# A decoder layer on eight cores: every eighth turn's low halves of the probabilities are subtracted on VectorE instead of POOL

## The chip, the cores and the metric

The kernel runs on eight NeuronCores of one Trainium2 chip, on two dies of four cores each. The cores do not talk to each other: each takes two of the sixteen batches and a copy of all weights. The metric is the device time, in microseconds, of the slowest core.

Each core has five engines that run their own instruction streams in order and wait for each other by semaphores: TensorE (PE, matrix products, and PEld, the loading of its weights), VectorE (DVE), ScalarE (ACT), GpSimd (POOL) and SyncE (SP, which here only issues transfers). SBUF is the working memory of 128 partitions, PSUM holds what TensorE writes.

## The reference

Per batch (256 tokens of 512 channels) there is a differential self-attention with 16 heads, a cross-attention with 16 heads over 256 channels, and a gated feed-forward block with ternary weights. After each of the three, the input is added and the sum is normalised over its channels. Cut to what is computed:

```python
# 1: differential self-attention, 16 heads, two maps of head size 16 per head
p1 = softmax(q1 @ k1.T * 16**-0.5);  p2 = softmax(q2 @ k2.T * 16**-0.5)
attn = p1 @ v - lambda_full * (p2 @ v)
attn = attn * rsqrt(mean(attn**2, -1) + 1e-5) * subln_weight * (1 - lambda_init)
x = layernorm(x + attn @ Wo.T)
# 2: cross-attention; x and ctx are read as (256 channels, 512 columns)
q, k, v = Wq @ x + bq, Wk @ ctx + bk, Wv @ ctx + bv
x = layernorm(x + (Wo @ (softmax(q.T @ k * SCALE) @ v) + bo))
# 3: feed-forward, weights rounded to -s, 0, +s with s = mean(|W|)
x = layernorm(x + (silu(x @ wu.T) * (x @ wg.T)) @ wd.T)
```

## The kernel before, in words

**Halves.** Products are made in 16-bit numbers. To keep accuracy, an operand is split into a high half, a 16-bit copy, and a low half, the difference between the 32-bit value and that copy. TensorE then multiplies both halves.

**Turns.** The two attentions are cut into 96 turns (`TURNS`), each of 1024 columns of 128 partitions: 16 turns for batch 0 and 16 for batch 1 in the first attention (turns 0 to 31), then 32 and 32 in the second (turns 32 to 95). A turn is named `(b, st, c)`: batch, attention 1 or 2, chunk. One turn goes through five steps:

- `S`, two halves: TensorE multiplies into PSUM (`ps_s`, L714 and L719), ScalarE takes the exponential (L917) into a slot of `prob32`, 32-bit, a ring of six slots (`N32`). The high half of a probability, `prob_hi`, is no copy: it is the upper 16 bits of each 32-bit word, read as bf16 with a step of two.
- `SUB`: POOL subtracts (L981): `prob_lo` = `prob32` minus `prob_hi`, 128x1024, into a ring of four f16 slots (`NPL`). It waits for the turn's exponentials and until TensorE has read the slot four turns earlier. All three tiles lie in `area_prob`.
- `AV`: TensorE multiplies both halves with the values into `ps_v` (L750), 16 products of each half per turn. It waits for the exponentials, for the `SUB` and for the earlier sums to be copied out.
- `AVE`: ScalarE copies `ps_v` to `sums` (L926).
- after every 4 turns of attention 1 the steps `R1`, `R1M`, `R1B` and `R1N` on VectorE: reciprocals, the difference of the two maps, the mean squares (L1199), then POOL raises them to the power -1/2 (`R1B`, L990), then VectorE scales the heads with it (`R1N`, L1204). After every 16 turns of attention 2 there is `R2` (L1214, L1215, L1219).

**Maxima.** Beside this run the row maxima for later turns: TensorE makes the scores once more (`A`, L692 and L697) into a ring of three PSUM banks (`ps_a`), VectorE reduces each to a maximum (`mcol`, L1156 and L1159), and `T` (L704, L1167, L1169) turns a group's maxima round; SP carries them into the rows from which `S` is computed. They run three groups ahead of the turns.

**Other work.** Between the turns TensorE makes the projections of the next stage (L619), transposes (L768) and, from about turn 70 on, the feed-forward of batch 0 (L792, L808). Each has VectorE work behind it: low halves (L1068, L1089, L1138, L1259), sums and normalisations (L1229, L1023 to L1026, L1238) and the gates (L1252, L1254). Two of POOL's other steps are small powers for the normalisations (L994, L999).

**What sets the order.** Every step has a due time, counted in turns (`TIMES`), and every engine adds a shift for each kind of step (`LAG`). Each engine's program is the list of its steps sorted by the sum (`ORDER`). An engine never overtakes: a step whose wait is open holds everything behind it on that engine.

Of the kernel before, what the change touches and what calls it, by code (L numbers as in the profile page):

```python
# [18 lines left out]
ALU, ACT, AX = mybir.AluOpType, mybir.ActivationFunctionType, mybir.AxisListType  # L19
# [28 lines left out]
N32, NPL = 6, 4  # L48
# [10 lines left out]
TURNS = [(b, st, c) for b, st in PHASES for c in range(CHUNKS[st])]  # L59
# [24 lines left out]
    "FTP step": 1.56,  # L84
}
LAG = {
# [185 lines left out]
def keys(eng, *kinds):  # L272
    return [s for s in ORDER[eng] if s[0] in kinds]
# [37 lines left out]
def turn(s):  # L311
    return TURNS.index(s[1:])


class Signal:


# [9 lines left out]
def decoder_kernel(nc, xT, x, ctx_in, wa, wx, w_ffn, sub_w, lam_in, b_qk, b_v, b_o, out):  # L327
    ctx = ExitStack()
    with ctx:
# [3 lines left out]
        def sem(name):  # L333
            return ctx.enter_context(nc.semaphore(name))
# [9 lines left out]
        prob32 = [area_prob[:, i * CHUNK:(i + 1) * CHUNK] for i in range(N32)]  # L344
        prob_hi = [prob32[i].bitcast(bf16)[:, 1:2 * CHUNK:2] for i in range(N32)]
        halves = area_prob[:, N32 * CHUNK:8192].bitcast(f16)
        prob_lo = [halves[:, i * CHUNK:(i + 1) * CHUNK] for i in range(NPL)]
# [123 lines left out]
        ctx_lo = Signal(sem("ctx_lo"), keys("dve", "V2L", "K2L"))  # L471
        value_done = Signal(sem("value_done"), keys("dve", "V2", "K2", "Q2"))
        y_done = Signal(sem("y_done"), keys("dve", "LN1", "LN2"))
        prob_lo_done = Signal(sem("prob_lo_done"), keys("pool", "SUB"))
        max_hi = Signal(sem("max_hi"), keys("dve", "T"))
        ms_done = Signal(sem("ms_done"), keys("dve", "R1B"))
        rms_done = Signal(sem("rms_done"), keys("pool", "R1B"))
# [133 lines left out]
        def _(pe):  # L611
# [19 lines left out]
            def step(s):  # L631
# [90 lines left out]
                elif kind == "AV":  # L722
# [11 lines left out]
                            pe.wait_ge(ctx_lo.sem, ctx_lo.at(("V2L", b, 1)))  # L734
                            pe.wait_ge(v_ones.sem, v_ones.at(("VONES", b)))
                    pe.wait_ge(exp_done.sem, exp_done.at(("S", b, st, c, 1)))
                    pe.wait_ge(prob_lo_done.sem, prob_lo_done.at(("SUB", b, st, c)))
                    halves_of = (prob_hi[turn(s) % N32], prob_lo[turn(s) % NPL])
                    start = first
                    for j in range(2):  # L740
# [217 lines left out]
        def _(pool):  # L958
# [14 lines left out]

            def step(s):
                kind = s[0]
                if kind == "SUB":
                    t = turn(s)
                    pool.wait_ge(exp_done.sem, exp_done.at(("S", *s[1:], 1)))
                    if t >= NPL:
                        pool.wait_ge(av_full.sem, av_full.at(("AV", *TURNS[t - NPL])))  # L980
                    pool.tensor_tensor(prob_lo[t % NPL], prob32[t % N32], prob_hi[t % N32], ALU.subtract)\  # L981
                        .then_inc(prob_lo_done.sem, 1)
                elif kind == "VONES":
                    b = s[1]
                    last = ("AV", b, 1, CHUNKS[1] - 1)
                    pool.wait_ge(av_full.sem, av_full.at(last))
                    pool.memset(v2[b][:, :, 32:33], 1.0).then_inc(v_ones.sem, 1)
                elif kind == "R1B":
                    pool.wait_ge(ms_done.sem, ms_done.at(s))
                    pool.tensor_tensor(rrms[:, s[2] % 2, :], msq[:, :], neg_half, ALU.pow).then_inc(rms_done.sem, 1)  # L990
                elif kind in ("LN1S", "LN2S"):
                    tb = s[2]
                    pool.wait_ge(var_done.sem, var_done.at(s))
                    pool.tensor_tensor(rstd[:, 0, tb:tb + 1], var[:, 0, tb:tb + 1], neg_half[:, 0:1], ALU.pow)\  # L994
                        .then_inc(rstd_done.sem, 1)
                elif kind == "FV":
                    tb = s[2]
                    pool.wait_ge(fvar_done.sem, fvar_done.at(s))
                    pool.tensor_tensor(rstd[:, 1, tb:tb + 1], var[:, 1, tb:tb + 1], neg_half[:, 0:1], ALU.pow)\  # L999
                        .then_inc(frstd_done.sem, 1)  # L1000
# [6 lines left out]
        def _(dve):  # L1007
# [96 lines left out]
            def step(s):  # L1104
                kind = s[0]
                if kind in LOW:
                    low_half(kind[:-1], s)
                elif kind == "W":
                    i = s[1]
                    if i == W_X:  # L1110
# [218 lines left out]
```

## Time and profile before

| what | before |
| --- | --- |
| runs | 476.58, 485.15 and 499.32 us, median 485.15 |
| profiled execution | 478.24 us, span of the slowest core 476.2 us (all cores 471.3 to 476.2) |
| busy in the span | PE 397.5, DVE 308.1, ACT 250.1, POOL 214.3 us |
| `SUB` on POOL (L981) | 96 of them, 184.8 us in all |
| mean granted TensorE clock | 0.784 on the slowest core |

Instants are microseconds from the span's start on the slowest core. A row of the timeline shows start, length, engine, line, operation, tiles and shapes, and, in square brackets, how long the engine stood idle before it and what ended that. Rows of several instructions of one line that follow each other are merged, with their count. `ps_s`, `ps_a`, `ps_v` and `ps_f` are PSUM tiles, all others lie in SBUF. Attention 1 lasts until about 207 us, attention 2 until 413 us, and from 338 us on TensorE mainly makes the feed-forward.

### The profile page before, as it was taken

How to read it: one execution, taken by the hardware profiler on the slowest of the kernel's cores; microseconds unless marked ns; L12 is line 12 of the kernel's file. 1: busy time of each engine (PE TensorE's matmuls, PEld its weight loads, DVE VectorE, ACT ScalarE, POOL GpSimd, SP SyncE). 2: the span in 40 equal slices, each digit the busy share in tenths (PEclk: the TensorE clock that was granted, in tenths of full speed). 3: DMA queues.
4: the chain of work that ended last, by engine and by line, in shares of the span. 5: the costliest groups of instructions: out<-in, count | busy, mean ns of one | idle time of the engine just before them, and what ended most of it. 6: DMA issues, size and time to landing. Idle time of an engine off the chain costs nothing.

```text
span 476.2 us, 8364 instructions; the slowest of 8 cores (471.3 to 476.2 us)
## 1 busy us (share of the span) xinstructions
PE 397.5 (83%) x3226; PEld 213.1 (45%) x3226; DVE 308.1 (65%) x570; ACT 250.1 (53%) x437; POOL 214.3 (45%) x131
## 2 busy tenths in 40 slices
PE   0965399788978669697699889988999989989995
PEld 0731157444454332242235333333566665548852
DVE  1539657478477979776776766577568854365642
ACT  3424059567373572283367688874686465314410
POOL 7000335754562664247246666872645558500000
PEclk9995579789579675555967855557699999999999
DMA  8786346745724250631113462371100000000001
GB/s 214 209 201 140 89 178 179 204 169 79 257 77 149 38 119 22 95 90 46 39 46 90 57 189 90 77 167 46 45 2 2 2 2 1 2 22 24 1 1 44
DMA packets 18567, 41.74 MB, mean 88 GB/s; under 512 B 3424, under 2 KB 9696, under 8 KB 18144
## 3 DMA queue, kind: packets, MB, share of 16 engines
q1 hardware_dynamic: 18528, 41.20, 33.4%
q8 instruction: 26, 0.43, 0.4%
q14 instruction: 13, 0.11, 0.1%
HBM read 33.72 MB, written 1.05 MB: 73 GB/s over the span
## 4 chain that ended last, share of the span: by engine, by line
PE 54%; DVE 20%; issue 8%; DMA 7%; ACT 5%; POOL 3%; SPq 3%; POOLq 0%; DVEq 0%; ACTq 0%
PE ps_f L619 10%; PE ps_f L792 7%; PE ps_a L697 7%; PE ps_v L750 6%; PE ps_s L719 6%; DVE mcol L1156 3%; PE ps_a L808 3%; PE ps_s L792 3%; PE ps_a L792 3%; DVE mcol L1159 3%; DMA area_ops<-qk_h 2%; PE ps_s L619 2%; SPq L587 2%; PE ps_a L692 2%; DMA area_ops<-mrow 2%
## 5 line engine op out<-in xcount | busy, mean ns | idle before, releaser
L981 POOL TENSOR_TENSOR area_prob<-area_prob 128x1024 f16<-128x1024 f32 x96 | 184.8, 1935 | 107.8 <-ACT area_prob L917 106.6
L917 ACT ACTIVATE area_prob<-ps_s 128x512 f32<-128x512 f32 x192 | 108.1, 601 | 34.6 <-PE ps_s L719 18.8
L1159 DVE TENSOR_REDUCE mcol<-ps_a 128x1 f32<-128x512 f32 x128 | 84.5, 685 | 25.1 <-PE ps_a L697 24.3
L697 PE MATMUL ps_a<-area_ops 48*128 48x512 f16 x128 | 65.8, 535 | 8.8 <-DVE mcol L1159 5.9
L750 PEld LDWEIGHTS ps_v<-values,area_prob 128*128 128x128 bf16 (+1 forms) x1536 | 54.5, 104 | 41.4 <-issue 22.6
L750 PE MATMUL ps_v<-values,area_prob 128*128 128x33 f16 (+1 forms) x1536 | 63.5, 193 | 6.1 <-ACT sums L926 5.9
L719 PE MATMUL ps_s<-area_ops 50*128 50x512 f16 x128 | 59.3, 492 | 4.6 <-ACT area_prob L917 2.6
L1156 DVE TENSOR_REDUCE mcol<-ps_a 128x2 f32<-128x512 f32 x64 | 42.6, 686 | 20.6 <-PE ps_a L692 20.2
L692 PE MATMUL ps_a<-area_ops 48*128 48x256 f16 x128 | 29.9, 334 | 15.5 <-DVE mcol L1156 8.9
L990 POOL TENSOR_TENSOR rrms<-msq,small 128x8 f32<-128x8 f32 x8 | 13.5, 1692 | 50.3 <-DVE msq L1199 46.2
L792 PE MATMUL ps_f<-fx_l,w 128*128 128x256 f16 x144 | 33.9, 281 | 0.0
L792 PE MATMUL ps_f<-fx_h,w 128*128 128x256 f16 x144 | 33.9, 280 | 0.0
L714 PE MATMUL ps_s<-area_ops 50*128 50x256 f16 x128 | 26.5, 317 | 6.2 <-DMA area_ops<-mrow 6.1
L926 ACT ACTIVATE sums<-ps_v 128x260 f32<-128x260 f32 (+1 forms) x48 | 19.0, 396 | 23.6 <-PE ps_v L750 23.6
L838 ACT ACTIVATE area_act<-area_act 128x1024 f32<-128x1024 f32 x24 | 25.7, 1070 | 9.7 <-DMA area_act<-in_w_ffn 9.7
L849 ACT ACTIVATE area_act<-area_act,small 128x1024 f32<-128x1024 f32 x24 | 27.6, 1150 | 1.8 <-DVE small L1131 1.8
L697 PEld LDWEIGHTS ps_a<-area_ops 48*128 48x128 f16 x128 | 13.9, 109 | 32.2 <-DVE mcol L1159 16.1
L856 ACT ACTIVATE w<-area_act,round_col 128x1024 fp8e4<-128x1024 f32 x24 | 27.7, 1155 | 0.0
L999 POOL TENSOR_TENSOR rstd<-var,small 128x1 f32<-128x1 f32 x4 | 2.2, 540 | 49.3 <-DVE var L1026 49.3
L692 PEld LDWEIGHTS ps_a<-area_ops 48*128 48x128 f16 x128 | 10.4, 106 | 29.6 <-DVE mcol L1156 17.3
L719 PEld LDWEIGHTS ps_s<-area_ops 50*128 50x128 f16 x128 | 12.1, 104 | 21.9 <-issue 10.7
L994 POOL TENSOR_TENSOR rstd<-var,small 128x1 f32<-128x1 f32 x8 | 5.4, 676 | 35.1 <-DVE var L1026 35.1
(197 smaller groups left out, 694.4 us busy)
## 6 DMA issues: line engine op xcount, KB each, us to landing
area_act<-in_w_ffn SPq DMA_DIRECT2D x48, 512.0 KB, 4.6
area_ops<-qk_h SPq DMA_DIRECT2D x32, 128.0 KB, 4.6
area_prob<-in_wa SPq DMA_DIRECT2D x4, 512.0 KB, 9.5
area_ops<-qk_l SPq DMA_DIRECT2D x16, 128.0 KB, 5.0
hid<-in_xT SPq DMA_DIRECT2D x2, 512.0 KB, 5.4
area_prob<-in_wa SPq DMA_DIRECT2D x1, 1024.0 KB, 13.4
area_act<-in_wx SPq DMA_DIRECT2D x1, 1024.0 KB, 14.4
hid<-in_ctx_in SPq DMA_DIRECT2D x2, 512.0 KB, 5.2
```

Source lines behind the costliest of these rows:

```text
L619: last = pe.matmul(dst, a, c, start=k == 0 and j == 0, stop=k == n - 1 and j == 2)
L692: last = pe.matmul(bank_a(s)[:, tb * T:(tb + 1) * T], q_op[0:ROWS_A, i * T + tb * P:i * T + tb * P + P], k_op[0:ROWS_A, i * T:(i + 1) * T] ...
L697: last = pe.matmul(bank_a(s), q_op[0:ROWS_A, i * P:(i + 1) * P], k_op[0:ROWS_A, h * D:(h + 1) * D], start=True, stop=True)
L719: last = pe.matmul(bank(s), k_op[0:ROWS_B, h * D + kb * P:h * D + kb * P + P], q_op[0:ROWS_B, h * D:(h + 1) * D], start=True, stop=True)
L750: last = pe.matmul(ps_v[:, r * width:(r + 1) * width], part[:, col:col + P], rhs, start=start, stop=True, skip_group_check=True)
L792: last = pe.matmul(bank(s)[:, w * T:(w + 1) * T], w8[:, w, k * E + e * P:k * E + e * P + P], half[:, k * T:(k + 1) * T], start=k == 0 and ...
L849: act.activation(w_stage[n % STAGES], w_stage[n % STAGES], ACT.Copy, scale=inv_sc[:, w:w + 1], bias=ROUND)\
L856: act.activation(w8[:, w, piece * WCOLS:(piece + 1) * WCOLS], w_stage[n % STAGES], ACT.Sign, bias=round_col[:, 0:1], saturate=False).then_ ...
L917: act.activation(prob32[t % N32][:, half * BANK:(half + 1) * BANK], bank(s), ACT.Exp, scale=SCALE)\
L981: pool.tensor_tensor(prob_lo[t % NPL], prob32[t % N32], prob_hi[t % N32], ALU.subtract)\
L1156: dve.tensor_reduce(mcol[:, g % NG, 2 * n:2 * n + 2], bank_a(s).rearrange("p (t k) -> p t k", t=TB), AX.X, ALU.max).then_inc(a_free.sem, 1)
L1159: dve.tensor_reduce(mcol[:, g % NG, n:n + 1], bank_a(s), AX.X, ALU.max).then_inc(a_free.sem, 1)
```

## The change

A list names twelve of the 96 turns, 3, 11, 19 and so on to 91. Their `SUB` is left out of POOL's program and put into VectorE's, with the same operands and the same two waits. There it stands where `TIMES` and VectorE's shift for `SUB` (0.86 turns) place it. The semaphore that tells TensorE of a finished `SUB` is split in two, one for each engine, and `AV` waits on the one of its turn's engine. Nothing else moves: the programs of TensorE, ScalarE and SP keep their order.

```diff
+SUB_ON_DVE = [3, 11, 19, 27, 35, 43, 51, 59, 67, 75, 83, 91]
...
+def sub_by(s):
+
+    return "dve" if turn(s) in SUB_ON_DVE else "pool"
...
-        prob_lo_done = Signal(sem("prob_lo_done"), keys("pool", "SUB"))
+        prob_lo_done = {e: Signal(sem(f"prob_lo_done_{e}"), [s for s in keys(e, "SUB") if sub_by(s) == e])
+                        for e in ("pool", "dve")}
...
-                    pe.wait_ge(prob_lo_done.sem, prob_lo_done.at(("SUB", b, st, c)))
+                    lows = prob_lo_done[sub_by(s)]
+                    pe.wait_ge(lows.sem, lows.at(("SUB", b, st, c)))
...
-                if kind == "SUB":
+                if kind == "SUB" and sub_by(s) == "pool":
...
+                elif kind == "SUB" and sub_by(s) == "dve":
+                    t = turn(s)
+                    dve.wait_ge(exp_done.sem, exp_done.at(("S", *s[1:], 1)))
+                    if t >= NPL:
+                        dve.wait_ge(av_full.sem, av_full.at(("AV", *TURNS[t - NPL])))
+                    dve.tensor_tensor(prob_lo[t % NPL], prob32[t % N32], prob_hi[t % N32], ALU.subtract)\
+                        .then_inc(prob_lo_done["dve"].sem, 1)
```

The lines of the changed kernel lie up to 15 further down, so its rows carry other numbers: `SUB` is L989 on POOL and L1121 on VectorE, the maxima L1171 and L1174, `T` L1182 and L1184, `R1N` L1219, the power L998, `R2` L1229 to L1234, the first low half of the values L1153.

VectorE around turn 19, in attention 1 of batch 1, before: the end of a mean square (L1198, L1199), maxima and `T`, the scaling `R1N` (L1204), a step of the values (L1138) and a low half of the transposed heads (L1089).

```order
L1199 TENSOR_SCALAR msq<-msq 128x8
L1156 TENSOR_REDUCE mcol<-ps_a 128x2
L1167 TENSOR_SCALAR mrow<-ps_a 8x128
L1169 SCALAR_TENSOR_TENSOR mrow<-ps_a,mrow 8x128
L1156 TENSOR_REDUCE mcol<-ps_a 128x2 x3
L1204 TENSOR_TENSOR area_act<-area_act,rrms 128x2x128
L1138 SCALAR_TENSOR_TENSOR area_act<-ps_f,bv_row 128x512
L1089 TENSOR_TENSOR act_l<-ps_f,act_h 128x512
```

The same piece of the changed kernel:

```order
L1214 TENSOR_SCALAR msq<-msq 128x8
L1171 TENSOR_REDUCE mcol<-ps_a 128x2
L1182 TENSOR_SCALAR mrow<-ps_a 8x128
L1184 SCALAR_TENSOR_TENSOR mrow<-ps_a,mrow 8x128
L1171 TENSOR_REDUCE mcol<-ps_a 128x2 x2
L1121 TENSOR_TENSOR area_prob<-area_prob 128x1024
L1171 TENSOR_REDUCE mcol<-ps_a 128x2
L1219 TENSOR_TENSOR area_act<-area_act,rrms 128x2x128
L1153 SCALAR_TENSOR_TENSOR area_act<-ps_f,bv_row 128x512
L1097 TENSOR_TENSOR act_l<-ps_f,act_h 128x512
```

The subtraction stands between the second and the third maximum, ahead of the scaling and of the step of the values.

POOL at the same place before: four `SUB`, the power for the mean squares, one `SUB` (turn 19), a memset of ones, three more.

```order
L981 TENSOR_TENSOR area_prob<-area_prob 128x1024 x4
L990 TENSOR_TENSOR rrms<-msq,small 128x8
L981 TENSOR_TENSOR area_prob<-area_prob 128x1024
L987 MEMSET values 128x64
L981 TENSOR_TENSOR area_prob<-area_prob 128x1024 x3
```

And in the changed kernel:

```order
L989 TENSOR_TENSOR area_prob<-area_prob 128x1024 x4
L998 TENSOR_TENSOR rrms<-msq,small 128x8
L995 MEMSET values 128x64
L989 TENSOR_TENSOR area_prob<-area_prob 128x1024 x3
L1002 TENSOR_TENSOR rstd<-var,small 128x1 x2
```

The `SUB` behind the power is gone, so the next one (turn 20) follows the power at once.

VectorE around turn 67, at the close of batch 0's second attention, before: `R2` (L1219 is its last step), maxima, a low half, and the sum and statistics of the normalisation.

```order
L1219 TENSOR_TENSOR area_act<-area_act,rec 128x4x128
L1159 TENSOR_REDUCE mcol<-ps_a 128x1 x2
L1089 TENSOR_TENSOR act_l<-ps_f,act_h 128x512
L1159 TENSOR_REDUCE mcol<-ps_a 128x1 x2
L1229 SCALAR_TENSOR_TENSOR area_act<-ps_f,area_act 128x512
L1159 TENSOR_REDUCE mcol<-ps_a 128x1
L1023 BN_STATS stats<-area_act 128x6
```

And in the changed kernel:

```order
L1234 TENSOR_TENSOR area_act<-area_act,rec 128x4x128
L1174 TENSOR_REDUCE mcol<-ps_a 128x1 x2
L1097 TENSOR_TENSOR act_l<-ps_f,act_h 128x512
L1174 TENSOR_REDUCE mcol<-ps_a 128x1 x2
L1244 SCALAR_TENSOR_TENSOR area_act<-ps_f,area_act 128x512
L1121 TENSOR_TENSOR area_prob<-area_prob 128x1024
L1174 TENSOR_REDUCE mcol<-ps_a 128x1
L1031 BN_STATS stats<-area_act 128x6
```

Here the subtraction stands behind the sum and ahead of a maximum and the statistics.

## Rows read from the trace of the kernel before

**Rows 1.** The page's chain that ended last, share of the span by engine

```profile
PE 54%; DVE 20%; issue 8%; DMA 7%; ACT 5%; POOL 3%; SPq 3%; POOLq 0%; DVEq 0%; ACTq 0%
```

**Rows 2.** The view of line L981: ns shortest/median/longest, and who waited

```profile
L981 POOL TENSOR_TENSOR area_prob<-area_prob x96: 1887/1892/2870, 46.9 to 409.9; 128x1024 f16<-128x1024 f32 x96
...
who waited for it (us, times):
busy tenths in 40 slices 0000334643541354146146666871645558500000
```

**Rows 3.** The views of lines L1204 and L1057, on VectorE, two SBUF operands each

```profile
L1204 DVE TENSOR_TENSOR area_act<-area_act,rrms x8: 409/892/2105, 85.3 to 218.0; 128x256 f32<-128x256 f32 x8
...
L1057 DVE TENSOR_TENSOR fx_l<-hid,fx_h x2: 1225/2086/2947, 9.5 to 49.7; 128x1024 f16<-128x1024 f32 x2
```

**Rows 4.** Timeline around turn 3, POOL and VectorE

```profile
71.06 1.89 POOL L981 TENSOR_TENSOR area_prob<-area_prob 128x1024 f16<-128x1024 f32 x1 [3.62 <-ACT area_prob L917]
...
75.38 0.69 DVE L1156 TENSOR_REDUCE mcol<-ps_a 128x2 f32<-128x512 f32 x1 [2.17 <-PE ps_a L692]
```

**Rows 5.** Timeline around turn 11, POOL, VectorE and TensorE

```profile
102.02 3.92 POOL L981 TENSOR_TENSOR area_prob<-area_prob 128x1024 f16<-128x1024 f32 x2
...
105.52 0.69 DVE L1068 SCALAR_TENSOR_TENSOR values<-ps_f,values 128x512 f16<-128x512 f32 x1
...
106.26 0.66 PE L768 MATMUL ps_f<-ident,area_act 128*128 128x128 f32 x4
```

**Rows 6.** Timeline around turn 19, POOL, VectorE and TensorE

```profile
136.88 1.90 POOL L981 TENSOR_TENSOR area_prob<-area_prob 128x1024 f16<-128x1024 f32 x1
...
140.07 0.69 DVE L1138 SCALAR_TENSOR_TENSOR area_act<-ps_f,bv_row 128x512 f32<-128x512 f32 x1 [1.02 <-issue]
...
141.13 0.66 PE L768 MATMUL ps_f<-ident,area_act 128*128 128x128 f32 x4
```

**Rows 7.** Timeline around turn 27, POOL, VectorE and TensorE

```profile
174.69 1.64 POOL L990 TENSOR_TENSOR rrms<-msq,small 128x8 f32<-128x8 f32 x1 [4.10 <-DVE msq L1199]
...
174.83 0.15 DVE L1128 TENSOR_TENSOR small<-small 128x1 f32<-128x1 f32 x1
...
176.37 2.10 DVE L1204 TENSOR_TENSOR area_act<-area_act,rrms 128x256 f32<-128x256 f32 x1 [0.80 <-POOL rrms L990]
...
179.13 2.40 PE L697 MATMUL ps_a<-area_ops 48*128 48x512 f16 x4 [2.92 <-DVE mcol L1159]
```

**Rows 8.** Timeline around turn 35, VectorE and TensorE

```profile
217.97 1.52 DVE L1204 TENSOR_TENSOR area_act<-area_act,rrms 128x256 f32<-128x256 f32 x1
...
219.64 1.08 PE L768 MATMUL ps_f<-ident,area_act 128*128 128x128 f32 x4 [1.21 <-DVE area_act L1204]
```

**Rows 9.** Timeline after turn 43 (VectorE) and around turn 59 (POOL, TensorE)

```profile
256.85 0.69 DVE L1138 SCALAR_TENSOR_TENSOR area_act<-ps_f,bv_row 128x512 f32<-128x512 f32 x1 [2.04 <-PE ps_f L619]
...
299.79 3.74 POOL L981 TENSOR_TENSOR area_prob<-area_prob 128x1024 f16<-128x1024 f32 x2 [0.50 <-ACT area_prob L917]
...
302.96 1.06 PE L697 MATMUL ps_a<-area_ops 48*128 48x512 f16 x2
```

**Rows 10.** Timeline around turn 67, VectorE and TensorE

```profile
316.47 2.26 DVE L1219 TENSOR_TENSOR area_act<-area_act,rec 128x512 f32<-128x512 f32 x1
...
318.88 0.87 PE L768 MATMUL ps_f<-ident,area_act 128*128 128x128 f32 x3 [1.35 <-DVE area_act L1219]
```

**Rows 11.** Timeline behind turns 75 and 91 on VectorE

```profile
356.52 0.42 DVE L1252 SCALAR_TENSOR_TENSOR hid<-tanh_b,ps_f 128x256 f32<-128x256 f32 x1 [1.39 <-ACT tanh_b L943]
...
411.41 0.75 DVE L1264 SCALAR_TENSOR_TENSOR area_act<-ps_f,small,area_act 128x512 f32<-128x512 f32 x1 [11.15 <-PE ps_f L808]
```

**Rows 12.** Busy by stretch (PE PEld DVE ACT POOL, then PEclk), and chain pieces

```profile
150.00:175.00 25.00, 18.51 (x176) 10.41 (x174) 22.46 (x51) 13.63 (x29) 12.55 (x8) 0.80 0.40 84
...
137.30 2.67 PE ps_f L619 x12
...
147.12 1.50 PE ps_f L619 x12
```

More of the change, by code:

```diff
@@ L981, in step @@
                     pool.tensor_tensor(prob_lo[t % NPL], prob32[t % N32], prob_hi[t % N32], ALU.subtract)\
-                        .then_inc(prob_lo_done.sem, 1)
+                        .then_inc(prob_lo_done["pool"].sem, 1)
                 elif kind == "VONES":
```

## The prediction

> **What bounds the kernel now.** I read the page's chain first: TensorE holds 54% of it, VectorE 20%, POOL 3% [rows 1]. So the kernel mainly runs at the pace of TensorE's ordered program, broken where that program waits for VectorE. POOL hardly appears. The view of its subtraction line says the same from the other side: 96 subtractions of 1.89 us, and the list of those who waited for one is empty [rows 2]. TensorE comes to a turn's `AV` later than POOL has done, so an earlier low half buys nothing there.
>
> Then I asked what such a subtraction costs on VectorE. The nearest operation is the low half of `x`, also 128x1024 from 32-bit, with both operands in SBUF: 1.23 us undisturbed, 2.95 us at worst [rows 3]. The scaling `R1N`, again with two SBUF operands, spreads from 0.41 to 2.10 us [rows 3]. Its worst case shows why: it is issued at 176.37, 0.07 us behind the start of a POOL subtraction, and ends at 178.47, some 0.28 us after that one's 1.89 us are over [rows 7]. So a two-operand VectorE instruction stands still while POOL subtracts, and after release it needs 0.13 us less than alone (0.28 against 0.41). I price a moved subtraction at 1.2 us where POOL is idle, and at the rest of POOL's running subtraction plus 1.1 us where it is not.
>
> Last I looked, for each of the twelve places, at what VectorE did there, whether its next wait covers the delay, and who waits for it.
>
> **The change part by part.** POOL loses 12 x 1.89 = 22.7 us of work [rows 2]. By the empty list of waiters I count that as nothing by itself, with one exception at turn 67. The split semaphore adds no instruction. VectorE gains twelve subtractions. The exponentials and the freed slot, for which they wait, are there in time at all twelve, so the price is the subtraction and the wait for POOL.
>
> - Turn 3. POOL subtracts from 71.06 to 72.95, so ours ends at 72.95 + 1.1 = 74.05. The two maxima behind it (0.69 each) end by 75.4, and before the next VectorE waited until 75.38 for TensorE [rows 4]: 0.
> - Turn 11. POOL's first subtraction behind its power, now turn 12's, runs from 102.02 to 103.91; ours ends at 105.0. Two maxima and the scaling follow (some 1.55 us), so the step of the values starts at 106.55 instead of 105.52. The transposes start at 106.26, 0.05 us after that step's end [rows 5], and move with it: +1.0.
> - Turn 19. Turn 20's subtraction holds ours from 136.88 to 138.77; ours ends at 139.87; turn 21's, queued on POOL, goes next until 141.76 and holds the scaling, which ends at 142.04. The step of the values takes 0.69 more, so the transposes leave at 142.75 instead of 141.13 [rows 6]: +1.6.
> - Turn 27. POOL is idle; ours starts at about 174.55, right behind the mean square that also releases the power, and ends at 175.75. The power, issued at 174.69, is held by it for 1.0 us; turn 28's subtraction follows the power and stops the scaling as turn 27's did before. TensorE stood 2.92 us for the maximum behind that scaling [rows 7]: +1.0.
> - Turn 35. `T` and a maximum, 1.2 us together, lie between ours and the scaling of 217.97, so ours starts at 216.8, while the power still runs, and ends at 218.0. POOL's next subtraction then runs until 219.9 and holds the scaling, which ends at 220.2 instead of 219.49. TensorE already waits 1.21 us for it [rows 8]: +0.7.
> - Turns 43 and 51. POOL is idle, the delay is 1.2 us, and VectorE idled 2.04 us two maxima later [rows 9]; turn 51 is alike. The turned maxima that also slip belong to a group three ahead: 0.
> - Turn 59. POOL's subtraction of 299.79 holds ours until 301.68; it ends at 302.78, and `T` behind it frees its bank at 303.4. TensorE wants that bank at 302.96 [rows 9]: +0.45.
> - Turn 67. The last step of `R2` took 2.26 us because this very subtraction ran on POOL; other VectorE steps of 128x512 take 0.69 [rows 6]. TensorE stood 1.35 us for it [rows 10], which goes: -1.35. Later ours, 1.2 us long, stands ahead of the statistics on which the normalisation waits: +1.2. Together -0.15.
> - Turns 75 and 83. At turn 75 VectorE idled 1.39 us for ScalarE, until 356.52 [rows 11]; ours, of 1.2 us or held a few tenths by the end of a POOL subtraction, just fits. Turn 83 is alike. I count 0 and +0.1. Turn 91: VectorE then idled 11.15 us [rows 11]: 0.
>
> Sum: 1.0 + 1.6 + 1.0 + 0.7 + 0.45 - 0.15 + 0.1 = 4.7 us. The profiled execution took 478.24 us, so 482.9 us, 1.0% more. The median of the three runs shown is 485.15, some 6.9 above that execution, so a median of after may also stand a few us above my sum.
>
> One row speaks against a rule here. At turn 27 a VectorE product of two SBUF operands (L1128) took 0.15 us at 174.83, in the middle of POOL's power of 174.69 to 176.33 [rows 7]; so the power does not hold VectorE all its time, and at turn 35 I let ours start at once. The Trainium skill (SBUF — State Buffer, "Who interferes with whom") says that a VectorE instruction with two SBUF inputs and a POOL instruction that reads SBUF exclude each other, the first to start for its whole instruction. By that, ours would wait at turn 35 until the power's end, the scaling would end some 0.4 us later, and the sum would be 5.1 instead of 4.7. For the subtractions the trace agrees with the page (0.41 to 2.10 us).
>
> Bounds: if other late inputs cover every delay, only the gain of 1.35 us is left, 476.9 us. If each of turns 11, 19, 27, 35 and 59 pays the full 1.9 + 1.1 = 3.0 us and 67 nets 1.65, it is 16.7 us more, 494.9 us. I take values near the lower third, since each was followed to the instruction that waits.
>
> **The rivals.**
>
> *The delays are covered.* For it: VectorE is busy 308 of 476 us, and a shift in TensorE's program can be swallowed by a later wait for ScalarE or a transfer. Against it: in five places TensorE waits for VectorE, or starts within 0.4 us of being freed by it. It gives 476.9 to 479 us.
>
> *POOL was the brake after all.* If the subtractions paced the turns, each moved one would save 1.89 - 1.1 = 0.8 us, 12 x 0.8 = 9.6, so 468.6 us, faster by 2%. For it: behind a power POOL works off two or more in a row [rows 5]. Against it: the empty list of waiters [rows 2]. The Trainium skill's rule for this side (GPSIMD Engine Reference, "Engine selection") is that elementwise operations of two inputs belong on VectorE, as POOL is about half as fast. The ratio here is 1.89 to 1.23 us, but no row shows anyone waiting for it.
>
> *The clock falls, slower.* Mechanism: TensorE's new waits at turns 11, 19 and 27 make it idle more, and the granted clock drops from 2.4 to 1.2 GHz over stretches that it now has in full. In 150 to 175 us the granted share is 0.80, that is 60% of the time in full, with TensorE busy for 18.51 us [rows 12]. Twelve equal products take 1.50 us at the higher level and 2.67 at the lower [rows 12], 0.78 times as much again. 0.6 x 18.51 x 0.78 = 8.7 us on top of 4.7 makes 491.6 us, 2.8% slower. It decides if the granted share of that stretch falls to 0.5. For it: that stretch already lies between lower ones. Against it: the added waits are 1 to 1.6 us each, while waits of over 2 us stand there already.
>
> That the change does not do what it says I exclude: the order of both programs shows twelve subtractions gone from POOL and twelve in VectorE.
>
> **How the numbers follow.** My sum: 0.65, its own range 477 to 491. Delays covered: 0.15. POOL the brake: 0.05. The clock: 0.15. I predict 482.9 us. The range 475 to 494 leaves out POOL as the brake and the worst of the clock, and lets the median stand above the profiled execution. A difference of 2%, 9.6 us, is about what a measurement of this kernel can tell from none. Faster by more: 0.05. Slower by more: 0.20 (the clock, and 0.05 from the upper end of my sum). Within: 0.75.
>
> **What would show it.** VectorE's subtractions should last 1.2 us at turns 27, 35, 43, 51 and 67 and 2 to 3 us at 3, 11, 19, 59 and 91, ending 1.1 us after a POOL subtraction. The scaling of turns 19 to 35 should still be stopped. The transposes behind turns 11, 19 and 35 should come 1.0, 1.6 and 0.7 us later against a mark before them, those behind turn 67 about 1.4 us earlier. The feed-forward from 340 us on should show no longer cycle. I am wrong if an `AV` waits for a subtraction, if the sum of the delays disappears by 340 us, or if the stretches at full clock shift.

## The result, and the profile of the changed kernel

The changed kernel takes 485.2 us (median of 4 runs, 483.9 to 488.4). Against the kernel before in the same runs the ratio is 1.018, 95% interval 1.010 to 1.027. Two of that kernel's four runs, 485.15 and 499.32 us, were disturbed and are left out of it. Timed again later, beside three experiments, the ratio was 1.0175 (1.013 to 1.022). The profiled execution took 483.93 us, its cores 477.8 to 482.1.

The page of the changed kernel, its slowest core: span, busy times, the chain by engine, and the groups of the subtraction on either engine (count | busy us, mean ns | idle before).

```profile
span 482.1 us, 8364 instructions; the slowest of 8 cores (477.8 to 482.1 us)
...
PE 402.9 (84%) x3226; PEld 215.4 (45%) x3226; DVE 326.0 (68%) x582; ACT 250.5 (52%) x437; POOL 196.8 (41%) x119
...
PE 56%; DVE 21%; issue 7%; DMA 6%; SPq 3%; POOL 3%; ACT 2%; POOLq 0%; DVEq 0%; ACTq 0%
...
L989 POOL TENSOR_TENSOR area_prob<-area_prob 128x1024 f16<-128x1024 f32 x84 | 166.4, 1989 | 128.9 <-ACT area_prob L925 128.2
...
L1121 DVE TENSOR_TENSOR area_prob<-area_prob 128x1024 f16<-128x1024 f32 x12 | 23.4, 1950 | 0.2 <-ACT area_prob L925 0.2
```

POOL's busy time fell by 17.5 us and VectorE's rose by 17.9. TensorE's part of the chain, 54% in [rows 1], is now 56%. TensorE is busy 5.4 us longer with the same 3226 products, and the mean granted clock of the slowest core is 0.772 instead of 0.784. Products that last longer without being more are a matter of the clock, and that is where nearly half of the loss lies.

**Where the time went.** I took the start of each turn's first `AV` product on every core, before and after, and the steps between the two. The table has the mean over the eight cores; the eight values of a row on waits lie within 0.5 us of each other, but for turns 11 and 19 (up to 2.2 and 2.5) and 67.

| stretch | predicted, us | measured, us | what it is |
| --- | --- | --- | --- |
| turns 10 to 18 | +1.0 | +0.8 and -0.8 | turn 11's wait; three cores 1 to 4 us earlier by the clock |
| turn 19 | +1.6 | +1.7 | wait for VectorE |
| turns 19 to 21 | 0 | +1.6 | lower clock |
| turn 27 | +1.0 | +0.8 | wait for VectorE |
| turns 35 to 39 | +0.7 | +0.5 and -0.5 | the wait, then given back |
| turns 39 to 51 | 0 | +2.3 (1.2 to 4.1) | lower clock |
| turn 59 | +0.45 | +0.6 | wait for VectorE |
| turns 64 to 68 | -0.15 | -1.4 and +1.2 | `R2` free of POOL; the statistics later |
| turns 72 to 95 | +0.1 | 0.0 | |

These rows make 6.8 us. Two small steps that I did not follow, 0.1 at turn 23 and 0.3 at turn 29, bring it to 7.2 from turn 10 to the end. The steps on waits that the prediction sums make 3.6, less what was given back, and the rest 3.6, of which the clock in this table makes 3.1.

**The waits.** Turn 19 in the timeline of the changed kernel's slowest core:

```profile
135.38 4.73 POOL L989 TENSOR_TENSOR area_prob<-area_prob 128x1024 f16<-128x1024 f32 x2
135.94 2.42 DVE L1121 TENSOR_TENSOR area_prob<-area_prob 128x1024 f16<-128x1024 f32 x1
...
138.88 1.51 DVE L1219 TENSOR_TENSOR area_act<-area_act,rrms 128x256 f32<-128x256 f32 x1
140.31 0.68 DVE L1153 SCALAR_TENSOR_TENSOR area_act<-ps_f,bv_row 128x512 f32<-128x512 f32 x1
...
141.04 0.66 PE L776 MATMUL ps_f<-ident,area_act 128*128 128x128 f32 x4 [1.49 <-DVE area_act L1153]
```

POOL's first subtraction, of 1.89 us, would end at 137.27; VectorE's ends at 138.36, 1.09 later than that. POOL's second is now itself held (4.73 us for two instead of 3.8), and it stops the scaling, 1.51 us instead of 0.41. The transposes, which followed the step of the values by at most 0.4 us in [rows 6], now leave TensorE idle for 1.49 us.

**The clock behind turn 19.** Two kernels on core 0, whose early clock is alike in both. Windows of the trace: length, busy us and instructions of PE, PEld, DVE, ACT and POOL, then the granted clock (1.00 is 2.4 GHz, 0.50 is 1.2 GHz) and two numbers on transfers. Before:

```profile
139.00:142.00 3.00, 3.00 (x33) 1.96 (x33) 1.66 (x3) 2.98 (x6) 2.15 (x2) 1.00 0.78 307
142.00:146.00 4.00, 3.69 (x24) 1.99 (x23) 2.08 (x5) 1.08 (x4) 1.38 (x1) 1.00 0.22 36
```

And the changed kernel:

```profile
139.00:142.00 3.00, 1.48 (x12) 0.80 (x10) 1.82 (x2) 1.47 (x3) 0.94 (x1) 1.00 0.94 335
142.00:146.00 4.00, 4.00 (x28) 2.12 (x28) 3.04 (x6) 2.94 (x7) 2.02 (x1) 0.57 0.02 5
```

In a stretch at the higher level TensorE was busy for 1.48 of 3 us where it had been busy throughout, and in most of the next stretch the clock is at 1.2 GHz (0.57 granted). That costs the second 1.6 us of the table: a wait of 1.6 us was paid twice.

**The clock in turns 39 to 51.** The 24 us that follow the stretch at full clock of turns 37 to 39, again on core 0, before:

```profile
234.00:258.00 24.00, 22.29 (x157) 9.21 (x158) 16.58 (x27) 16.91 (x27) 12.24 (x7) 0.64 0.24 67
```

The changed kernel:

```profile
238.00:262.00 24.00, 22.05 (x129) 8.26 (x129) 16.63 (x26) 15.04 (x24) 10.42 (x6) 0.51 0.23 67
```

Before, some of this stretch is granted in full on every core (0.64 to 0.69). After, it is at the lower level on all eight, 0.50 to 0.57, and on three of them, the slowest included, it stays there some 7 us longer. Across all kernels of this study the time from turn 39 to turn 51 falls into three groups: within 0.2 us of before, 1.2 to 6.5 us longer, or 1.1 to 2.5 us shorter. Below, a core of the first kind has *kept* this stretch, one of the second *lost* it, one of the third *gained*.

### The profile page after: what moved, and what is told of

The parts are those of the page before. It is cut to its first block, busy times and chain, and to the rows that moved or that the text cites. A ratio compares the mean times of both kernels' runs of the same rounds, so it can differ in the third digit from the quotient of the medians.

```text
span 482.1 us, 8364 instructions; the slowest of 8 cores (477.8 to 482.1 us)
## 1 busy us (share of the span) xinstructions
PE 402.9 (84%) x3226; PEld 215.4 (45%) x3226; DVE 326.0 (68%) x582; ACT 250.5 (52%) x437; POOL 196.8 (41%) x119
## 4 chain that ended last, share of the span: by engine, by line
PE 56%; DVE 21%; issue 7%; DMA 6%; SPq 3%; POOL 3%; ACT 2%; POOLq 0%; DVEq 0%; ACTq 0%
PE ps_f L626 10%; PE ps_s L726 8%; PE ps_a L704 7%; PE ps_v L758 7%; PE ps_f L800 6%; DVE mcol L1171 4%; PE ps_a L816 3%; SPq L594 3%; PE ps_a L800 3%; PE ps_s L800 3%; DVE mcol L1174 2%; DMA area_ops<-qk_h 2%; PE ps_s L626 2%; PE ps_a L699 2%; DVE area_prob L1121 2%
## 5 line engine op out<-in xcount | busy, mean ns | idle before, releaser
L989 POOL TENSOR_TENSOR area_prob<-area_prob 128x1024 f16<-128x1024 f32 x84 | 166.4, 1989 | 128.9 <-ACT area_prob L925 128.2
L1174 DVE TENSOR_REDUCE mcol<-ps_a 128x1 f32<-128x512 f32 x128 | 84.5, 685 | 24.5 <-PE ps_a L704 23.9
L704 PE MATMUL ps_a<-area_ops 48*128 48x512 f16 x128 | 67.9, 550 | 10.8 <-DVE mcol L1174 6.0
L726 PE MATMUL ps_s<-area_ops 50*128 50x512 f16 x128 | 61.3, 510 | 3.7 <-DMA area_ops<-mrow 2.0
L1171 DVE TENSOR_REDUCE mcol<-ps_a 128x2 f32<-128x512 f32 x64 | 42.7, 685 | 16.5 <-PE ps_a L699 16.0
L998 POOL TENSOR_TENSOR rrms<-msq,small 128x8 f32<-128x8 f32 x8 | 14.5, 1806 | 52.5 <-DVE msq L1214 48.4
L1121 DVE TENSOR_TENSOR area_prob<-area_prob 128x1024 f16<-128x1024 f32 x12 | 23.4, 1950 | 0.2 <-ACT area_prob L925 0.2
L1007 POOL TENSOR_TENSOR rstd<-var,small 128x1 f32<-128x1 f32 x4 | 2.2, 542 | 49.3 <-DVE var L1034 49.3
```

Of the source, the lines that this page charges most:

```text
L704: last = pe.matmul(bank_a(s), q_op[0:ROWS_A, i * P:(i + 1) * P], k_op[0:ROWS_A, h * D:(h + 1) * D], start=True, stop=True)
L726: last = pe.matmul(bank(s), k_op[0:ROWS_B, h * D + kb * P:h * D + kb * P + P], q_op[0:ROWS_B, h * D:(h + 1) * D], start=True, stop=True)
L1121: dve.tensor_tensor(prob_lo[t % NPL], prob32[t % N32], prob_hi[t % N32], ALU.subtract)\
L1171: dve.tensor_reduce(mcol[:, g % NG, 2 * n:2 * n + 2], bank_a(s).rearrange("p (t k) -> p t k", t=TB), AX.X, ALU.max).then_inc(a_free.sem, 1)
L1174: dve.tensor_reduce(mcol[:, g % NG, n:n + 1], bank_a(s), AX.X, ALU.max).then_inc(a_free.sem, 1)
```

## Experiments

All are list variants of the change unless said otherwise. A ratio is to the kernel before in the same call; the shift is that of the median over the cores of all runs compared. The cores lost and gained are counted in one execution, the profiled one, which was the longest of its kernel for no_19, one_operand and pair_27_35. The ratios of no_19 and only_27 rest on three runs each.

| kernel | turns moved | ratio (95%) | shift, us | cores of 8 lost / gained |
| --- | --- | --- | --- | --- |
| change, again | all twelve | 1.0175 (1.013 to 1.022) | +8.0 | 6 / 0 |
| only_19 | 19 | 1.006 (1.003 to 1.009) | +2.3 | 3 / 1 |
| no_19 | the other eleven | 1.010 (1.004 to 1.017) | +4.0 | 8 / 0 |
| second_attention | 35 to 91 | 1.002 (0.999 to 1.006) | 0.0 | 3 / 0 |
| quiet_five | 3, 51, 75, 83, 91 | 1.0015 (0.998 to 1.005) | +0.4 | 0 / 0 |
| only_27 | 27 | 1.013 (1.005 to 1.021) | +2.0 | 3 / 4 |
| only_35 | 35 | 1.002 (1.000 to 1.005) | -0.4 | 0 / 3 |
| pair_27_35 | 27, 35 | 1.013 (1.008 to 1.017) | +6.4 | 8 / 0 |
| pair_19_27 | 19, 27 | 1.011 (1.008 to 1.015) | +4.3 | 0 / 1 |
| no_19_27 | the other ten | 1.003 (1.000 to 1.006) | +1.0 | 1 / 1 |
| left_out | none; eleven not computed | 1.000 (0.997 to 1.004) | +0.3 | 0 / 3 |
| idle_places | ten others, and 67 and 83 at other places | 1.001 (0.997 to 1.004) | +0.8 | 1 / 1 |
| one_operand | all twelve | 1.010 (1.007 to 1.013) | +3.5 | 7 / 1 |
| repeat_19 | none | 1.0005 (0.998 to 1.004) | +0.4 | 1 / 2 |
| yield_before | none | 1.002 (0.999 to 1.005) | +0.8 | 2 / 0 |
| idle_yield | as idle_places | 1.001 (0.998 to 1.004) | -0.8 | 2 / 3 |

### Is it the places, VectorE's load, or POOL?

T1 says that the places count and that the clock answers to the delay there, T2 that VectorE's added work does, T3 that POOL was the brake. First one place, and all others:

```diff
-SUB_ON_DVE = [3, 11, 19, 27, 35, 43, 51, 59, 67, 75, 83, 91]
+SUB_ON_DVE = [19]                                               # only_19
+SUB_ON_DVE = [3, 11, 27, 35, 43, 51, 59, 67, 75, 83, 91]        # no_19
+SUB_ON_DVE = [35, 43, 51, 59, 67, 75, 83, 91]                   # second_attention
```

> Only turn 19 is moved, the other 95 subtractions stay on POOL. Places and clock (the cost lies at a few places where TensorE waits for VectorE, and in short stretches of full clock lost behind them): the AV of turn 20 comes 1.5 us later by the wait alone, and 3.0 us later if the granted clock falls for a window near 142 us as it did in the changed kernel; in all +1.5 to +3 us, 1.003 to 1.006 of before. VectorE's load (each of the twelve costs about the same, as it adds to a busy engine): 6.2 us by twelve, +0.5 us.

> Eleven turns moved, all but turn 19. Places and clock: the median core ends about 3 us later than before, half of the changed kernel's 6.2, with no jump between turns 18 and 20. VectorE's load: eleven twelfths of 6.2, +5.7 us.

> Only the eight turns of the second attention are moved (35 to 91). Places and clock: +1.1 us by the waits at 35 and 59 and the gain at 67, and 2 to 4 us more if the full-clock windows between 238 and 270 us are lost as in the changed kernel; the feed-forward part adds nothing. VectorE's load: eight twelfths of 6.2, +4.1 us, spread over all eight.

One subtraction of twelve costs a third of the loss: in only_19 every core is 1.5 to 2.2 us late at turn 19 and, at turn 20, another 1.6 to 3.1. T2 is out for this place. Without it the loss is still 1.0%, more than T1 had put there, and all of the second attention costs nothing measurable.

In left_out the subtractions of turns 11 to 91 are not made by anyone and `AV` does not wait for them, so the low halves there are old ones:

```diff
 elif kind == "SUB" and sub_by(s) == "dve":
-    ...
+    pass
...
-    pe.wait_ge(lows.sem, lows.at(("SUB", b, st, c)))
+    if sub_by(s) == "pool":
+        pe.wait_ge(lows.sem, lows.at(("SUB", b, st, c)))
```

> The subtractions of turns 11 to 91 (eleven) are left out altogether: neither POOL nor VectorE does them, and TensorE takes what the slot held. This is the relief of POOL by itself. Places and clock: the last step of R2 behind turn 63 is no longer held up by turn 67's subtraction, -1.35 us, and little else; 0.99 to 1.00 of before. POOL as the brake: eleven turns earlier by 1.89 us or a part of it, -9 us or more, 0.98.

POOL loses 21 us of work, VectorE gains none, and the time stays. T3 is out. Turn 66 does come 1.3 us earlier for the freed `R2`, but by turn 71 five cores have lost 1.9 us again. The stretch in which core 0 of the kernel before is back at the higher clock, and the one that answers to it in left_out:

```profile
340.00:343.00 3.00, 3.00 (x35) 2.04 (x33) 2.51 (x6) 2.00 (x3) 1.89 (x1) 0.97 0.00 0
```

```profile
338.00:341.00 3.00, 3.00 (x14) 1.54 (x14) 1.25 (x4) 1.32 (x2) 0.98 (x1) 0.50 0.01 1
```

So a gain, too, was taken by the clock, and relieving POOL of these eleven subtractions gives nothing.

The same work in other places: for each of twelve turns, of which only 67 and 83 are in the change too, the subtraction is set behind an instruction after which VectorE of the kernel before stands idle.

```diff
+BEHIND = {12: ('VVL', 1, 0), 18: ('A', 1, 1, 18), 20: ('LN1', 0, 0), 36: ('A', 0, 2, 37), ...}
+for n, s in BEHIND.items():
+    low = ("SUB", *TURNS[n])
+    ORDER["dve"].remove(low)
+    ORDER["dve"].insert(ORDER["dve"].index(s) + 1, low)
```

> Twelve subtractions on VectorE again, but those of turns 12, 18, 20, 36, 44, 52, 62, 67, 71, 83, 86 and 90, each set by hand into a stretch in which VectorE of the kernel before stands idle for 1.4 to 11 us. T1 (what counts is the place: a subtraction costs what it delays there, and the clock answers to the delay): 0 at eleven of them, -1.35 us at turn 67, ratio 0.995 to 1.000. T2 (the work on VectorE itself costs, 0.5 to 0.7 us for each of the twelve wherever it stands): 1.013 to 1.018, as the change did. T3 (POOL was the brake): 0.98.

```profile
L998 POOL TENSOR_TENSOR area_prob<-area_prob 128x1024 f16<-128x1024 f32 x84 | 163.5, 1955 | 125.1 <-ACT area_prob L934 124.6
...
L1130 DVE TENSOR_TENSOR area_prob<-area_prob 128x1024 f16<-128x1024 f32 x12 | 19.3, 1609 | 0.0
```

The page shows the same move, 12 of 96 subtractions and 19.3 us on VectorE, at a ratio of 1.001. That settles T1 against T2: the load costs nothing, its place does. The gain that I expected of turn 67's move came, 1.4 us at turn 65 on every core, and by turn 71 six cores had lost 1.9 us, as in left_out. The five places that the prediction counts at next to nothing bear it out from within the change:

```diff
+SUB_ON_DVE = [3, 51, 75, 83, 91]      # quiet_five
```

> The subtractions of turns 3, 51, 75, 83 and 91 on VectorE, those that the prediction counts at 0 (83 at 0.1). T1: 0, ratio 0.998 to 1.002, and no step in the turns' times at any of the five. T2 (load, 0.5 to 0.7 us each): 1.005 to 1.007.

No turn's time has a step at any of the five.

### What delays TensorE at turn 19?

Two kernels ask whether it is the hold between VectorE and POOL, or VectorE's time alone. In one_operand VectorE's twelve instructions read one SBUF operand (their low halves are zero), in repeat_19 POOL keeps all subtractions and VectorE takes one maximum from PSUM four times.

```diff
-dve.tensor_tensor(prob_lo[t % NPL], prob32[t % N32], prob_hi[t % N32], ALU.subtract)
+dve.tensor_scalar(prob_lo[t % NPL], prob_hi[t % N32], 0.0, None, ALU.mult)         # one_operand
...
+for _ in range(3 if s == ("A", 1, 1, 23) else 0):                                  # repeat_19
+    chained(dve.tensor_reduce(mcol[:, g % NG, 2 * n:2 * n + 2], ..., AX.X, ALU.max))
```

> The change with its places, but VectorE's twelve instructions read one SBUF operand instead of two (prob_hi times 0), so the low halves of these turns are zero. Same place, same writes. T1a (the hold by POOL's running subtraction makes the delay): turn 19's 1.5 us and its clock loss of 1.5 us fall to 0.6 or less, the one at turn 11 too, ratio 1.005 to 1.010. T1b (the place alone counts, 1.2 us of occupation do it): 1.015 to 1.018. T2 (load): 1.018 if it lasts as long, less in proportion if it is shorter.

> The kernel before, all subtractions on POOL, but VectorE takes one maximum of PSUM three times more than needed, 2.2 us, at the place where turn 19's subtraction stands in the change. No added work reads or writes area_prob. T1 (what counts is VectorE's lateness at this place): turn 19 late by 1.5 to 3.9 us and one or two more by the clock between 139 and 160 us, ratio 1.005 to 1.011, at least what only_19 had. T1 with the SBUF operands as the cause: 0 to 0.7 us, 1.000 to 1.002.

Turn 19 on core 0 of only_19, of one_operand and of repeat_19:

```profile
132.91 4.72 POOL L989 TENSOR_TENSOR area_prob<-area_prob 128x1024 f16<-128x1024 f32 x2
133.46 2.42 DVE L1121 TENSOR_TENSOR area_prob<-area_prob 128x1024 f16<-128x1024 f32 x1
...
136.40 1.51 DVE L1219 TENSOR_TENSOR area_act<-area_act,rrms 128x256 f32<-128x256 f32 x1
...
138.57 0.78 PE L776 MATMUL ps_f<-ident,area_act 128*128 128x128 f32 x4 [1.97 <-DVE area_act L1153]
```

```profile
136.00 1.88 DVE L1121 TENSOR_SCALAR area_prob<-area_prob 128x1024 f16<-128x1024 bf16 x1
...
140.57 0.66 PE L776 MATMUL ps_f<-ident,area_act 128*128 128x128 f32 x4 [0.96 <-DVE area_act L1153]
```

```profile
134.30 2.13 DVE L1157 TENSOR_REDUCE mcol<-ps_a 128x2 f32<-128x512 f32 x3
135.60 3.93 POOL L981 TENSOR_TENSOR area_prob<-area_prob 128x1024 f16<-128x1024 f32 x2
...
137.08 0.69 DVE L1207 TENSOR_TENSOR area_act<-area_act,rrms 128x256 f32<-128x256 f32 x1
...
138.43 0.66 PE L768 MATMUL ps_f<-ident,area_act 128*128 128x128 f32 x4 [0.45 <-DVE area_act L1138]
```

My expectation of repeat_19 by T1 missed. Nearly as much added time, 2.13 against 2.42 us, makes TensorE wait 0.45 us instead of 1.97, turn 19 comes 0.6 us late, and the clock behind it stays up on every core. VectorE's maxima and POOL's subtractions do not hold each other (3.93 us for two), and POOL's running subtraction is nearly done when the scaling starts, so this one takes 0.69 us instead of 1.51. So the hold, first of the subtraction and then of the scaling by POOL's next one, is most of turn 19's price. one_operand is no clean test of it, since a one-operand instruction was held as well, 1.88 us here and 0.68 at its shortest. It stands between the two: 0.96 us of wait, turn 19 late by 1.0 us, no fall of the clock at turn 20 on any core. A wait of 1.5 us or more at turn 19 was paid twice on 31 of the 32 cores of the four profiles with this subtraction on VectorE (both of the change, only_19, pair_19_27), the 0.5 and 1.0 us of these two kernels on none of 16. What one_operand keeps of the loss lies in turns 39 to 51, lost on 7 of 8 cores.

### Which place upsets turns 39 to 51?

```diff
+SUB_ON_DVE = [27]                                       # only_27
+SUB_ON_DVE = [35]                                       # only_35
+SUB_ON_DVE = [27, 35]                                   # pair_27_35
+SUB_ON_DVE = [19, 27]                                   # pair_19_27
+SUB_ON_DVE = [3, 11, 35, 43, 51, 59, 67, 75, 83, 91]    # no_19_27
```

> Of the twelve only turn 27's subtraction on VectorE. In the kernels so far the maxima of turns 27 to 35 came 0.9 to 1.0 us later for it, and 232 to 265 us fell to the lower clock on 7 or 8 of 8 cores where both turn 27 and turn 35 were moved (the change, no_19, one_operand), on 3 of 8 where only 35 and later or only 19 were. T1 with turn 27 as the trigger: +0.9 at turn 27, and +2 to +3.5 more between turns 40 and 50 on at least 6 cores, ratio 1.004 to 1.009. T1 with turn 35 or both as the trigger: +0.9 and no more on at least 5 cores, 1.000 to 1.003. T2 (load): 1.001 to 1.002.

> Of the twelve only turn 35's subtraction on VectorE. T1 with turn 35 as the trigger: +0.5 at turn 35 and the lower clock in 232 to 265 us on at least 6 cores, +2 to +3.5 by turn 50, ratio 1.004 to 1.008. T1 with turn 27 or both as the trigger: +0.5 and the lower clock on 3 cores or fewer, 0.999 to 1.003. T2: 1.001 to 1.002.

> Only the subtractions of turns 27 and 35 on VectorE. If turn 27 alone upsets the clock in 232 to 270 us: as only_27, a wider spread of the cores and a ratio of 1.005 to 1.013, both gains and losses among the cores. If the two together lose the full stretches on 7 or 8 of 8 cores, as in the change: 1.009 to 1.013, and no core below 469 us. If turn 27's loss in the runs of only_27 was chance: 1.002 to 1.004.

> Only the subtractions of turns 19 and 27 on VectorE. If these two carry the change's loss: waits of 1.5 and 0.9 us, 1.5 by the clock behind turn 19 and the lost full stretches in 232 to 270 us on at least 5 cores, ratio 1.014 to 1.020. If the loss needs others of the twelve too (11, 35, 59, 67): no more than the sum of the waits and of only_19's clock loss, 4 us, 1.006 to 1.010.

> The change without those two: ten subtractions on VectorE, in the change's places. If turns 19 and 27 carry the loss: ratio 0.998 to 1.004. If the others do, or VectorE's load: 1.009 to 1.013.

> The changed kernel once more, timed in more runs beside these three: 1.015 to 1.022, the median core 6 us above that of the kernel before. Below 1.010 the four runs of the result would have overstated it.

The answering 24 us on core 0 of pair_27_35, and of only_27:

```profile
240.00:264.00 24.00, 22.37 (x129) 8.27 (x129) 14.63 (x25) 15.37 (x24) 11.36 (x6) 0.50 0.23 67
```

```profile
233.00:257.00 24.00, 21.93 (x197) 10.13 (x198) 18.72 (x30) 19.23 (x31) 14.36 (x8) 0.79 0.23 67
```

Turn 27 alone lets the stretch go either way, lost on three cores and gained on four, and since the slowest core counts, its ratio is 1.013. Turn 35 alone costs nothing: its 0.5 us are given back within four turns. Both together lose the stretch on all eight cores, 4.3 us between turns 39 and 51, and in no kernel that leaves one of the two out are more than three lost. pair_19_27 has 0.7 and twice 1.6 us, keeps the stretch on seven cores and gains it on one; 1.011 is a little above what I expected of that. Without 19 and 27 the change is at 1.003.

So of the 1.8%, turn 19 carries about 0.7 (0.6 alone, and no_19 lacks 0.7), turns 27 and 35 together 1.0 to 1.3, and the other nine next to nothing. Turn 11 is not quite free of it: on 6 of the 40 cores of the five profiles that move it (both of the change, no_19, no_19_27, one_operand), turns 9 to 12 took 4.1 to 4.5 us longer than before. TensorE was idle there for 3.5 to 3.8 us and granted 0.81 to 0.82, against 1.1 us and 0.88 on core 0 of no_19. The slowest cores of change_again, no_19_27 and one_operand are among them.

How late the core is does not decide the stretch: a core of only_19 is later by then, and five of eight keep or gain it. What goes with the outcome is an earlier instant: how long after turn 35's first `AV` product the clock rises to the level of 2.4 GHz. A core of the kernel before, whose turn 35 starts at 219.9:

```profile
215.00:224.00 9.00, 7.79 (x45) 3.10 (x42) 4.77 (x7) 3.92 (x6) 7.81 (x5) 0.50 0.08 11
224.00:234.00 10.00, 6.86 (x57) 2.91 (x55) 7.94 (x16) 1.72 (x4) 3.34 (x3) 0.99 0.13 45
```

And one of pair_27_35, where it starts at 220.2:

```profile
214.00:223.00 9.00, 7.29 (x49) 3.00 (x50) 6.03 (x10) 3.92 (x6) 6.80 (x4) 0.51 0.01 2
223.00:233.00 10.00, 7.35 (x60) 3.18 (x58) 7.49 (x16) 1.71 (x3) 3.62 (x4) 1.00 0.17 53
```

The rise comes 4.2 us after turn 35 on the first and 2.6 on the second. The 144 cores of the 18 profiles sort by it:

| rise after turn 35, us | cores | stretch of turns 39 to 51 |
| --- | --- | --- |
| 2.26 to 3.21 | 42 | lost on all |
| 3.24 to 3.44 | 14 | gained on all |
| 3.46 to 4.54 | 73 | kept on 71, lost on 2 |
| 4.66 to 4.80 | 6 | gained on all |
| 5.00 to 5.46 | 9 | lost on all |

The kernel before has 3.7 to 4.2 us. Turn 27's delay or turn 35's alone leaves 15 of 16 cores at 3.1 to 3.7, on either side of the borders, and both together bring seven of eight to 2.5 to 2.9. So the two delays add up and bring turn 35 some 1.3 us nearer to the rise. That is an order that the kernels show; why the clock goes by it, the traces do not tell.

### A version that beats both?

The holds suggest one: let POOL's first subtraction behind a power wait until VectorE has scaled the heads, in the kernel before, where that of turn 67 also waits for `R2` (yield_before), and in idle_places (idle_yield).

```diff
+YIELD[following] = ("R1N", *s[1:])    # following: POOL's next SUB behind the power R1B of s
...
+if s in YIELD:
+    pool.wait_ge(attn_done.sem, attn_done.at(YIELD[s]))
```

> The kernel before, all subtractions on POOL, but POOL's first subtraction behind each power for the mean squares waits until VectorE has scaled the heads, and that of turn 67 until R2 is done. So POOL no longer holds these VectorE steps. T1: gains of about 0.2, 0.5, 1.7 and 1.1 us at turns 11, 19, 27 and 35 and 1.35 at 67, 4.8 us in all, ratio 0.990; 1.000 if stretches at the lower clock take it back. T3 (POOL is the brake): slower, 1.01, since POOL idles 0.4 to 1 us more at nine places.

> Both edits: the twelve subtractions in VectorE's idle stretches and POOL's first subtraction behind each power waiting for the scaling. T1: the gains add, 4.8 us, ratio 0.990, at best 0.985 where the clock keeps its full stretches. T2 (load): 1.005 to 1.01. T3: 0.98 or below by the moved work.

Neither is faster. Turn 35 came 1.1 us and turn 66 1.3 us earlier in yield_before, as expected. The gains that I expected at turns 11 and 19 did not come, turn 26 came 1.2 later, of which turn 27 gave back 0.6, and behind turn 70 six cores lost 1.9 us to the clock, as in left_out. I found no version that beats the kernel before.

## Why the prediction was wrong

**The direction and size.** The predicted 482.9 us stand 1.0 below the profiled execution and 2.3 below the median, which lies inside the range. That nearness is in part luck: the waits came out 1.1 us smaller than summed, and the clock, which the sum leaves out, added 3.1. The forecast was no measurable change, and the kernel is slower by 1.8%, an interval that leaves out zero. The sum had said 1.0%, and what made the difference was named in the prediction: "I am wrong if the stretches at full clock shift". They did.

**Reading of the bound: right.** No one waits for a subtraction on either engine in the changed kernel, and left_out, at 1.000, shows that POOL had nothing to give. The Trainium skill's rule (GPSIMD Engine Reference, "Engine selection"), that two-input elementwise work belongs on VectorE because POOL is about half as fast, points the same way as the trace, but the ratio here is 1.5 (1.89 to 1.22 us). Followed in the change's places it cost 1.8%, in twelve idle ones nothing.

**The price of a moved subtraction: right.** 1.22 us alone, and 1.09 behind the end of a POOL subtraction. At turn 43 POOL ran, and it took 2.18 instead of the 1.2 I expected, at no cost. Turns 27 and 35, on the slowest core:

```profile
175.98 1.22 DVE L1121 TENSOR_TENSOR area_prob<-area_prob 128x1024 f16<-128x1024 f32 x1
176.16 2.56 POOL L998 TENSOR_TENSOR rrms<-msq,small 128x8 f32<-128x8 f32 x1 [4.09 <-DVE msq L1214]
...
178.74 2.11 DVE L1219 TENSOR_TENSOR area_act<-area_act,rrms 128x256 f32<-128x256 f32 x1 [0.61 <-POOL rrms L998]
...
218.07 1.64 POOL L998 TENSOR_TENSOR rrms<-msq,small 128x8 f32<-128x8 f32 x1 [3.14 <-DVE msq L1214]
...
219.10 1.22 DVE L1121 TENSOR_TENSOR area_prob<-area_prob 128x1024 f16<-128x1024 f32 x1
...
221.46 0.89 DVE L1219 TENSOR_TENSOR area_act<-area_act,rrms 128x256 f32<-128x256 f32 x1
```

At turn 27 VectorE's subtraction holds the power by 0.92 us (2.56 instead of 1.64, predicted 1.0), and the scaling is stopped as before. At turn 35 it starts 0.6 us before the power's end and still takes its 1.22. So the rule that I weighed (the Trainium skill, SBUF — State Buffer, "Who interferes with whom": the first to start has the shared ports for its whole instruction) does not hold for this power once it runs, as [rows 7] had it; it holds for subtractions.

**The waits: right, some a little high.** 4.7 us were predicted and 3.6 measured, each found at its place. Turn 11 gave 0.6 on seven cores instead of 1.0. Turn 35's 0.5 was given back, which the sum did not foresee. At turn 67 both parts came, on the slowest core as these rows show: the last step of `R2` at 0.69 us instead of 2.26, and 1.22 us ahead of the statistics.

```profile
323.52 0.69 DVE L1234 TENSOR_TENSOR area_act<-area_act,rec 128x512 f32<-128x512 f32 x1
...
331.00 1.22 DVE L1121 TENSOR_TENSOR area_prob<-area_prob 128x1024 f16<-128x1024 f32 x1
```

**The clock: the step that failed.** The sum has no term for it. The rival that has one was put at 150 to 175 us, in one stretch, at 0.15, and against it stood that waits of over 2 us were there already. In the changed kernel that stretch still has a granted share of 0.80. The clock fell at two places next to the delays instead, 142 to 146 us and 238 to 262 us, and cost 1.6 and 1.2 to 4.1 us. The argument against was wrong in kind: what mattered was not whether such waits exist, but that a new one of 1.5 us fell into a stretch at the higher level, at turn 19, and that the delays of turns 27 and 35 moved turn 35 against the rise of the clock behind it.

**The metric.** The time is that of the slowest of eight cores, whose clock histories differ from run to run. In the last runs the median core of the change is 8.0 us later, and the slowest is 4.4 us above it, against 3.4 before. A spread of outcomes among the cores is itself a cost: only_27 has more cores that gain than lose in its profile and a ratio of 1.013.

## What to carry to other kernels

An instruction moved to another engine is priced at its place: what stands behind it on the new engine and who waits there. At twelve idle places the same move cost nothing, and without two places of the twelve, turns 19 and 27, most of the loss was gone. Where the clock goes up and down within the kernel, mark its stretches at the higher level first. A wait that falls into one may have to be paid twice (here 1.5 us were, 0.5 and 1.0 were not), a delay of 1.3 us in all can lose a stretch that either part alone mostly leaves, and a gain can be taken back the same way. Check with one kernel that leaves the work out whether the engine to be relieved has anything to give.

## What was not expected of the hardware

- A running two-operand VectorE instruction holds the start of a small POOL power (2.56 us instead of 1.64), while a running power does not hold a two-operand VectorE instruction (1.22 us).
- VectorE's `tensor_scalar` with one SBUF operand, 128x1024 from bf16 to f16, was held beside POOL's subtraction, up to 2.40 us against 0.68 alone. The Trainium skill (SBUF — State Buffer, "Who interferes with whom") names `tensor_scalar` among the operations that can take both ports, and this trace agrees. `tensor_reduce` from PSUM kept its 0.69 us.
- Eight cores with the same program differ in their clock: in only_27 the same 24 us are granted at 0.50 on some cores and 0.79 on others, worth 6.5 us between turns 39 and 51 (4.1 us longer than before, or 2.4 shorter).
